# Expert stage of an attention-and-experts kernel: second product rounded in three parts, sum held transposed, norms spread over the next chunk

### What does this kernel compute?

```python
x = x + norm(attn1(norm(x)))          # 16 heads of 8 features, softmax over 256 keys
x = x + norm(ffn(norm(x)))

def ffn(x):
    h = layernorm(x, ln_g, ln_b)
    ...                                # 16 causal heads of 64 features, q and k of unit length
    h = layernorm(out @ Wo, ln_g, ln_b)
    gate = softmax(h @ gate_w + gate_b)                           # 8 experts, all of them used
    hid = gelu_tanh(einsum('bsd,edf->bsef', h, w1) + b1)          # 128 -> 512
    exp_out = einsum('bsef,efd->bsed', hid, w2) + b2              # 512 -> 128
    moe = einsum('bse,bsed->bsd', gate, exp_out)
    return layernorm(moe, ln_g, ln_b)
```

### Which lines change?

The second weights are split into a high and a low part of float32r, as the first ones were, and the second product becomes twelve products of 512 columns with the weights as the fixed operand, so that its result has features on the partitions and tokens in the columns. Gelu is written back to its PSUM bank; ScalarE copies it rounded into SBUF, and VectorE subtracts to get the low part. A bank is free once that subtraction is done. The gates are transposed once, go to DRAM and come back broadcast over the partitions, a row for each expert and chunk; VectorE adds the bias of the second layer and multiplies with the gate in one instruction, and GpSimd adds to the sum. The finished sum of a chunk is transposed on TensorE during the next chunk, and its norms are cut into six pieces that VectorE does between the next chunk's experts; GpSimd does their scale, shift and residual add. Weights are split during stage B, one expert's matrix in each of its 16 batches. The loops of stage C, and those of SyncE and GpSimd, are unrolled. Longer stretches of removed lines, which stand in the kernel above, are left out of the diff.

```diff
+        wqkvo_at = (nc.sbuf_base + 31) // 32 * 32
+        wqkvo = sb("wqkvo", [P, 4 * H2 * D2])
+        wq_sb, wk_sb, wv_sb = (wqkvo[:, i * H2 * D2:(i + 1) * H2 * D2] for i in range(3))
+        wo_sb = wqkvo[:, 3 * H2 * D2:].rearrange("p (k e) -> p k e", e=E)
...
-        w2_sb = sb("w2_sb", [P, NE * FC, E])
-        b2_sb = sb("b2_sb", [P, E])
+        w2_hi = sb("w2_hi", [P, NE * FC, E], F32R)
+        w2_lo = sb("w2_lo", [P, NE * FC, E], F32R)
...
-        hid = work[:, 0:2 * FC * CW].rearrange("p (a c t) -> p a c t", a=2, c=FC)
-        acc = sb("acc", [P, CT, P])
-        gch = sb("gch", [P, CT, NE])
-        gT = sb("gT", [P, CW])
+        gTs = hT
+        gB = work[:, STK // 2:STK // 2 + NE * CW].rearrange("p (e t) -> p e t", e=NE)
+        hid_hi = over("hid_hi", wqkvo_at, [P, 2, FC, CW], F32R)
+        hid_lo = over("hid_lo", shared_at, [P, 2, FC, CW], F32R)
+        tmpg = rr[:, :, :, :].rearrange("p a b s -> p a (b s)")
+        acc = sb("acc", [P, CW])
         fin = sb("fin", [P, 2, CT, P])
...
+        nrm = sq[:, :, :].rearrange("p a s -> p (a s)").rearrange("p (i d) -> p i d", i=CT)
+        hc_hi = sb("hc_hi", [P, 2, CW], F32R)
+        hc_lo = sb("hc_lo", [P, 2, CW], F32R)
...
+            def expert_weights(n):
+                if n >= 2:
+                    sp.wait_ge(w_lo, n - 1)
+                if n < NE:
+                    src = w1[n]
+                    dst = fin[:, n % 2, :, :].rearrange("p i d -> p (i d)")
+                else:
+                    src = w2[n - NE].rearrange("(c f) d -> f c d", f=P)
+                    dst = fin[:, n % 2, :, :]
+                sp.dma_start(dst, src).then_inc(s_w1[n % 2], 16)
...
+            for n in range(2 * NE):
+                expert_weights(n)
+
+            def gate_rows(ch, e):
+                if ch > 0:
+                    sp.wait_ge(c_gate, (ch - 1) * NE + e + 1)
+                row = gates_dram[e:e + 1, ch * CW:(ch + 1) * CW]
+                sp.dma_start(gB[:, e, :], row.broadcast_to([P, CW])).then_inc(s_gb[e], 16)
+
+            def store(ch):
+                sp.wait_ge(c_fin, ch + 1)
+                sp.dma_start(out_rows[:, ch * CT:(ch + 1) * CT, :], fin[:, ch % 2, :, :]).then_inc(s_out, 16)
+
+            gates_b = gates_dram.rearrange("e (h n p) -> h n e p", h=2, p=P)
+            sp.wait_ge(c_gt, 1)
+            for h in range(2):
+                sp.dma_start(gates_b[h], gTs[:, h * P:(h + 1) * P]).then_inc(s_gd, 16)
+            sp.wait_ge(s_gd, 32)
             for e in range(NE):
...
+                gate_rows(0, e)
+            for ch in range(1, NCH):
+                for e in range(NE):
+                    gate_rows(ch, e)
+                    if e == 6 and ch >= 2:
+                        store(ch - 2)
+            store(NCH - 2)
+            store(NCH - 1)
+            sp.wait_ge(s_out, 16 * NCH)
...
+            def expert_weights(n, rest_only):
+                raw = fin[:, n % 2, :, :].rearrange("p i d -> p (i d)")
+                if n < NE:
+                    hi, lo = w1_hi[:, n, :], w1_lo[:, n, :]
+                else:
+                    hi, lo = (w[:, (n - NE) * FC:(n - NE + 1) * FC, :].rearrange("p c d -> p (c d)") for w in (w2_hi, w2_lo))
+                pool.wait_ge(s_w1[n % 2], 16 * (n // 2 + 1))
+                if not rest_only:
+                    nc.gpsimd.tensor_tensor(hi, raw, one[:, :].broadcast_to([P, FF]), ALU.mult).then_inc(w_hi, 1)
+                    return
+                pool.wait_ge(w_hi, n + 1)
+                nc.gpsimd.tensor_tensor(lo, raw, hi, ALU.subtract).then_inc(w_lo, 1)
...
+            def c_split(ch):
+                src = hTres[:, ch * CW:(ch + 1) * CW]
+                pool.wait_ge(b_res, 2 * ch + 3)
+                if ch >= 2:
+                    pool.wait_ge(c_h, (ch - 1) * (NE * FC))
+                nc.gpsimd.tensor_tensor(hc_hi[:, ch % 2, :], src, one[:, :].broadcast_to([P, CW]), ALU.mult).then_inc(c_x_hi, 1)
+                pool.wait_ge(c_x_hi, ch + 1)
+                nc.gpsimd.tensor_tensor(hc_lo[:, ch % 2, :], src, hc_hi[:, ch % 2, :], ALU.subtract).then_inc(c_x, 1)
+
+            def c_add(s):
+                pool.wait_ge(c_gate, s + 1)
+                if s % NE >= 2:
+                    pool.wait_ge(c_acc, added(s) - 1)
+                nc.gpsimd.tensor_tensor(acc[:, :], acc[:, :], tmpg[:, s % 2, :], ALU.add).then_inc(c_acc, 1)
+
+            def c_affine(ch):
+                pool.wait_ge(c_nrm, ch + 1)
+                if ch >= 1:
+                    pool.wait_ge(c_fin, ch)
+                nc.gpsimd.tensor_tensor(nrm, tmp[:, :, :], gnat[:, 0:1, :].broadcast_to([P, CT, P]), ALU.mult).then_inc(c_mul, 1)
+                pool.wait_ge(c_mul, ch + 1)
+                nc.gpsimd.tensor_tensor(tmp[:, :, :], nrm, gnat[:, 1:2, :].broadcast_to([P, CT, P]), ALU.add).then_inc(c_aff, 1)
+
+            def c_result(ch):
+                pool.wait_ge(c_nrm2, ch + 1)
+                if ch >= 2:
+                    pool.wait_ge(s_out, 16 * (ch - 1))
+                nc.gpsimd.tensor_tensor(fin[:, ch % 2, :, :], nrm, xres[:, ch * CW:(ch + 1) * CW].rearrange(
+                    "p (i d) -> p i d", i=CT), ALU.add).then_inc(c_fin, 1)
+
...
+            for b in range(NB):
                 for p in range(NP):
...
+                    b_normalize(b, p, b > 0)
+                    if p in (2, 4):
+                        expert_weights(b, p == 4)
+                    if b == NB - 1 and p == 6:
+                        c_split(0)
...
+            for s in range(1, NCH * NE + 1):
+                if (s - 1) % NE >= 1:
+                    c_add(s - 1)
+                if s > NE and s % NE == 4:
+                    c_affine(s // NE - 1)
+                if s >= 2 * NE and s % NE == 0:
+                    c_result(s // NE - 2)
+                if s % NE == 3 and s // NE + 1 < NCH:
+                    c_split(s // NE + 1)
+            c_affine(NCH - 1)
+            c_result(NCH - 1)
...
-            def c_up(ch, e):
+            def c_up(s):
+                ch, e = s // NE, s % NE
                 if e == 0:
                     pe.wait_ge(c_x, ch + 1)
                 for c in range(FC):
-                    if e >= 1:
-                        pe.wait_ge(c_hid, ch * (NE * FC) + ((e - 1) * FC + c + 1))
-
+                    if s >= 1:
+                        pe.wait_ge(c_lo, (s - 1) * FC + c + 1)
                     for i, (w, h) in enumerate(((w1_hi, hc_hi), (w1_hi, hc_lo), (w1_lo, hc_hi))):
-                        last = nc.tensor.matmul(HB[c][:, :], w[:, e, c * P:(c + 1) * P], h[:, :],
+                        last = nc.tensor.matmul(HB[c][:, :], w[:, e, c * P:(c + 1) * P], h[:, ch % 2, :],
                                                 start=(i == 0), stop=(i == 2))
                     last.then_inc(c_h, 1)
 
...
+            def c_down(s):
+                e = s % NE
+                pe.wait_ge(c_lo, (s + 1) * FC)
+                if s >= 2:
+                    pe.wait_ge(c_gate, s - 1)
+                for c in range(FC):
+                    for i, (w, h) in enumerate(((w2_hi, hid_hi), (w2_hi, hid_lo), (w2_lo, hid_hi))):
+                        last = nc.tensor.matmul(EB[s % 2][:, :], w[:, e * FC + c, :], h[:, s % 2, c, :],
+                                                start=(c == 0 and i == 0), stop=(c == FC - 1 and i == 2))
+                last.then_inc(c_e, 1)
+
+            def c_turn(ch):
+                pe.wait_ge(c_acc, added(ch * NE + NE - 1))
+                if ch >= 1:
+                    pe.wait_ge(c_nrm, ch)
                 for i in range(CT):
...
+                    last = nc.tensor.transpose(TR[:, i * P:(i + 1) * P], acc[:, i * P:(i + 1) * P], ident[:, :])
+                last.then_inc(c_tr, 1)
+
+            def c_turn_gates():
+                pe.wait_ge(b_gate, NB)
+                for h in range(2):
+                    last = nc.tensor.transpose(TR[:, h * P:(h + 1) * P], gates[:, h * P:(h + 1) * P], ident[:, :])
+                last.then_inc(c_gt_ps, 1)
+
+            for s in range(NCH * NE):
+                c_up(s)
+                if s == 0:
+                    c_turn_gates()
+                if s >= 1:
+                    c_down(s - 1)
+                if s % NE == 1 and s > NE:
+                    c_turn(s // NE - 1)
+            c_down(NCH * NE - 1)
+            c_turn(NCH - 1)
...
+            def c_gelu_of(s, c):
+                act.wait_ge(c_h, s * FC + c + 1)
+                b1_at = R_B1 + s % NE * FC + c
+                nc.scalar.activation(HB[c][:, :], HB[c][:, :], ACT.Gelu_apprx_tanh,
+                                     bias=vcols[:, b1_at:b1_at + 1], scale=1.0).then_inc(c_gelu, 1)
+
+            def c_high(s, c):
+                act.wait_ge(c_gelu, s * FC + c + 1)
+                if c == 0 and s >= 2:
+                    act.wait_ge(c_e, s - 1)
+                nc.scalar.copy(hid_hi[:, s % 2, c, :], HB[c][:, :]).then_inc(c_hi, 1)
+
+            for s in range(NCH * NE):
+                for c in range(FC):
```

(155 more changed lines are left out.)

48 lines of the change are left out of this document (2 added, 46 removed).

### What did one profiled run look like?

The page is one execution under the profiler, slowest core; times in us unless marked ns, Lnnn a source line. Parts: engine busy times, 40 slices in busy tenths (PEclk is TensorE's granted clock), DMA queues, the critical chain, the costliest instruction groups (busy, mean ns, idle before and its releaser), DMA issues.

```text
span 1551.4 us, 34874 instructions
## 1 busy us (share of the span) xinstructions
PE 1448.5 (93%) x10596; PEld 1085.4 (70%) x10596; DVE 991.7 (64%) x4262; ACT 1062.3 (68%) x2890; POOL 303.5 (20%) x360
## 2 busy tenths in 40 slices
PE   2888988898899999999999999999899999999995
PEld 1666666665566666666666666666699899899895
DVE  2888988897677777777777777776314433442344
ACT  1888887888688888888888888887544444444342
POOL 3011001102333333333333333333200000000000
PEclk7999999999899999999999999999999999999998
DMA  4434444355200000000000000000000000000000
GB/s 92 62 51 51 51 58 53 41 61 113 83 1 1 0 0 0 0 0 0 0 0 0 0 0 0 0 0 1 1 1 7 8 0 7 8 7 0 8 7 7
DMA packets 45143, 30.21 MB, mean 19 GB/s; under 512 B 2412, under 2 KB 42662, under 8 KB 45094
## 3 DMA queue, kind: packets, MB, share of 16 engines
q1 hardware_dynamic: 45094, 29.67, 12.6%
HBM read 21.27 MB, written 8.39 MB: 19 GB/s over the span
## 4 chain that ended last, share of the span: by engine, by line
PE 74%; DVE 8%; DMA 7%; issue 4%; ACT 3%; SPq 2%; POOL 1%; DVEq 0%; ACTq 0%; POOLq 0%
PE bank L729 13%; PE bank L717 10%; PE bank L593 7%; PE bank L613 7%; PE bank L623 7%; DMA work<-qk_parts 6%; PE bank L583 5%; PE bank L636 4%; PE bank L574 4%; PE bank L575 4%; PE bank L604 4%; PE bank L602 3%; PE bank L466 2%; ACT shared L809 2%; SPq L241 2%
## 5 line engine op out<-in xcount | busy, mean ns | idle before, releaser
L949 ACT ACTIVATE work<-bank,vcols 128x512 f32<-128x512 f32 x256 | 172.4, 688 | 209.3 <-PE bank L717 207.5
L317 POOL TENSOR_TENSOR shared<-shared,rblk 128x384 f32<-128x384 f32 x256 | 211.9, 828 | 482.4 <-DVE rblk L1134 482.4
L729 PEld LDWEIGHTS bank<-w_sb,work 128*128 128x128 f32 x2048 | 237.0, 192 | 8.2 <-DVE acc L1223 3.3
L809 ACT ACTIVATE shared<-bank,nmax 128x256 f32<-128x256 f32 x512 | 216.5, 487 | 38.2 <-DVE nmax L1037 35.8
L729 PE MATMUL bank<-w_sb,work 128*128 128x128 f32 x2048 | 237.9, 275 | 2.0 <-DVE acc L1223 2.0
L1225 DVE SCALAR_TENSOR_TENSOR acc<-bank,gch,acc 128x128 f32<-128x128 f32 x224 | 63.1, 344 | 235.7 <-PE bank L729 235.3
L1037 DVE TENSOR_REDUCE nmax<-bank 128x2 f32<-128x512 f32 x256 | 174.4, 682 | 50.7 <-PE bank L456 50.3
L466 PE MATMUL bank<-ident,shared 128*128 128x128 f32 x1024 | 160.0, 279 | 9.9 <-ACT hTres L788 9.4
L1139 DVE COPY shared<-bank 128x384 f32<-128x384 f32 x256 | 142.1, 555 | 33.2 <-PE bank L613 33.2
L593 PE MATMUL bank<-sq,blockones 128*128 128x512 f32 x256 | 134.9, 609 | 1.8 <-ACT sq L859 1.6
L456 PE MATMUL bank<-work 96*128 (+1 forms) x512 | 101.4, 280 | 37.0 <-DMA work<-qk_parts 25.9
(11 more groups left out here) (156 smaller groups left out, 2756.5 us busy)
## 6 DMA issues: line engine op xcount, KB each, us to landing
work<-qk_parts SPq DMA_DIRECT2D x192, 64.0 KB
qk_parts<-shared SPq DMA_DIRECT2D x16, 384.0 KB, 2.5
xres<-in_L_attn_x SPq DMA_DIRECT2D x4, 512.0 KB, 6.4
fin<-in_L_ffn_w SPq DMA_DIRECT2D x8, 256.0 KB, 2.6
out<-fin SPq DMA_DIRECT2D x8, 256.0 KB, 2.3
wq_sb<-in_L_ffn_Wq SPq DMA_DIRECT2D x1, 512.0 KB
wk_sb<-in_L_ffn_Wk SPq DMA_DIRECT2D x1, 512.0 KB
wv_sb<-in_L_ffn_Wv SPq DMA_DIRECT2D x1, 512.0 KB
```

What stands on the lines that cost most here:

```text
L317: nc.gpsimd.tensor_tensor(pr, pr, rblk[:, p % 2, t, :].unsqueeze(2).broadcast_to([P, 3, P]), ALU.mult).then_inc(b_pn, 1)
L729: last = nc.tensor.matmul(EB[e % 2][:, i * P:(i + 1) * P], hid[:, e % 2, c, i * P:(i + 1) * P], w2_sb[:, e * FC + c, :], start=(c == 0), s ...
L809: last = nc.scalar.activation(prob[:, k % 4, i, :], SB[score_bank(k)][:, i * S:(i + 1) * S], ACT.Exp, bias=nmax[:, k % 4, i:i + 1], scale=1.0)
L949: nc.scalar.activation(hid[:, e % 2, c, :], HB[c][:, :], ACT.Gelu_apprx_tanh, bias=vcols[:, R_B1 + e * FC + c:R_B1 + e * FC + c + 1], scal ...
```

### How fast was the old version?

| | |
|---|---|
| time, median of 3 runs | 1557.58 us (1554.86 to 1558.97) |
| the profiled execution | 1553.16 us, span 1551.4 us |
| TensorE matmul busy | 1448.5 us, 93% |
| VectorE, ScalarE, GpSimd busy | 991.7, 1062.3, 303.5 us |
| mean granted TensorE clock | 0.978 of full |
| first product of stage C starts | at 1112.02 us |
| starts of first-layer products inside an expert | 0.235 us apart |
| last second-layer products (the row starts at 1528.04 and lasts 7.30) | end at 1535.3 us |

### What was predicted before the run?

The prediction took TensorE to bound the expert stage and summed 1557.6 - 49 (second product) - 8 (bias products and gate transposes, net) + 3 (tail) = 1503.6 us. It expected 1503 us, range 1493 to 1522.

### What happened to the run time?

Faster: a run takes 2.7% less time than it did.

The changed kernel takes 1516.75 us (median of four runs, 1508.61 to 1518.30), the kernel before 1558.28 in the same comparison; the ratio is 0.9726, with a 95% interval from 0.9687 to 0.9765. The time lies inside the range given, 13.8 us above the value named.

The account below looks back on a forecast made before the run.

Parts of the forecast that it names:

- The main cause: Expert stage: TensorE stays the limit; the second layer as twelve 512-column products takes an expert from 6.38 to 5.62 us, removing 49 us.
- ScalarE and VectorE kept up: Expert stage: per expert ScalarE needs 5.1 us, VectorE 3.45 us, up to 5.9 with a piece of the norms.
- the stage's sum: Expert stage: 49 us go with the cheaper second product, 8 us with bias products and gate transposes less the new transposes.
- A piece of the norms: VectorE in the expert stage: up to 2.4 us of short linked steps; a bank still comes free just in time.
- GpSimd's own load: GpSimd in the expert stage: an add and at most a pair of instructions of some 1.3 us each.
- the weight splits: Second attention: weight splitting moves into GpSimd's idle time; no time was added for it in the sum.
- The tail: Last chunk, last product to end: 16 us before, about 3 us more from a GpSimd add, a turn and slower adds.
- a slower outcome: Expert stage: the chain over four banks does not overlap, 6.8 us an expert, near 1580 us; slower by over 0.3% given 0.03.

### Why was the prediction right, and where 13 us went?

**The main cause held.** The forecast was that TensorE is what the expert stage waits for, and that twelve rounded products of 512 columns in place of sixteen plain ones take an expert from 6.38 to 5.62 us. It measured 5.56. The kernel before with this alone (the low part of the hidden rows left out, and all other engines' work as it was) went from 1558.12 to 1517.13 us, a gain of 41 us. The whole change, at 1516.75 us, brings as much. So the cheaper second product is the cause of the measured outcome. That the two times agree so closely is chance: each of the two kernels loses some 10 us of its expert stage to waits of its own, for different reasons.

**ScalarE and VectorE kept up, as forecast.** A gelu took 0.670 us and its rounding copy 0.614, 5.1 us an expert, and the subtraction that makes the low part 0.686. The gelu written back to PSUM was a little cheaper than the one into SBUF before (0.688). The Trainium skill has this in "ScalarE: Activation LUTs", under "Step-by-step: what each stage is for": the ScalarE path to PSUM is the faster one; the trace agrees, by 0.018 us.

**The step that failed is the stage's sum.** It said that 49 us go with the product and 8 with the bias products and gate transposes, 57 in all, since the pieces of the norms would leave each bank free just in time. The stage lost 47.6 us, 9.4 less. Behind this is a TensorE wait of 1.54 us, 1.8 with what follows it, in six of the eight chunks, 10.7 us together. A piece of the norms was taken at 2.4 us at most, twelve linked steps at 0.2 us. The piece with the first reciprocal root of a chunk took 5.2, since three of its steps lasted 0.96 to 1.29 us where alone they take 0.17. Each lasted until the GpSimd instruction beside it ended: one was GpSimd's add to the sum, two were its rounding of the next chunk's input. GpSimd's own load had been added up and found small, and its placement against VectorE had not been looked at. With that rounding one expert earlier, and VectorE's work untouched, the six waits were gone, the stage took 365.0 us, 58.3 less than before the change, and the kernel 1501.52. So the sum of 57 was right for a stage without that collision.

**Which instructions were held up.** The steps from SBUF to SBUF took up to 1.29 us beside a GpSimd instruction. The subtraction, with one of its two inputs in PSUM, kept its 0.686 us in the 43 cases in which one of GpSimd's expert-stage instructions ran beside it. The Trainium skill has the rule in "SBUF — State Buffer", under "Who interferes with whom": a VectorE instruction with two SBUF inputs contends with a GpSimd instruction that reads SBUF. One in a two-port mode, which a tensor_scalar can enter, contends with GpSimd as well, and whoever issues second is blocked for the whole instruction. One with at most one SBUF input outside those modes does not contend. The trace agrees, by these numbers; which mode the two tensor_scalar steps were in it does not show.

**The start of the stage was left out of the sum.** Of the weight splits it was said that they fit into GpSimd's idle time in the second attention, and they did: a batch took 43.19 us before and after. Not counted was the rounding of the first chunk's input, 2.3 us on GpSimd just ahead of the normalisation of the last pair of heads, where that is what TensorE waits for. It cost a wait of 1.83 us, after which the granted clock fell from full to half, and the stage began 5.0 us later after the last batch but one. With the rounding moved behind the last pair it began 40.6 us after that mark, as early as before the change (40.8), and the kernel took 1508.79 us. In the profile of another kernel, with each chunk's norms in one stretch, the same wait came without the fall and cost about 1 us.

**The tail was right.** Forecast was 3 us more, measured 3.5: 16.1 to 19.6 us from the last product to the end.

**The pieces of the norms earn their place, which the sum did not say.** It credited them with nothing. In the changed kernel, where the hidden banks wait for VectorE, the norms in one stretch kept TensorE waiting 8.8 us in each of seven chunks, and the one run took 1581.13 us, slower than before the change. In the kernel before with the rounded product alone, the norms in one stretch cost nothing by themselves: half the chunks, with that stretch ahead of them, took 45.7 us without a wait. Where VectorE after the norms also waited 2.7 us for their store, TensorE waited 2.2 us, its clock then stood at half for some 3.4 us, and the chunk took 49.8 us. Leaving the norms out brought the stage from 379.6 to 367.3 us. The changed kernel takes away this pair too, since there GpSimd writes what is stored and VectorE does not wait for it. The forecast of a slower outcome, 6.8 us an expert for want of overlap, did not come: with 5.56 us an expert the four banks overlap.

Added up, by the spans of the two profiles: the stage without the collision -58.3, the collision +10.7, the last batch and its clock +5.0, the tail +3.5, a later start of the last batches +1.8, in all -37.3, where the forecast was -54. By the medians the difference is 13 us and not 17, as the profiled execution of before was 4.4 us faster than its median. GpSimd's two roundings moved out of the way together gave 1498.97 us. What of the 1.8 us is more than scatter stays open. With the rounding moved, GpSimd's add still made one step of each root in seven chunks 1.29 us long; it held up nothing that TensorE waited for.

### What carries over to other kernels?

When a product gets cheaper, look at once for what it had hidden: here VectorE's norms in one stretch and the wait for their store behind them, nearly free at 6.38 us an expert, cost 12 us of the stage at 5.6. When work goes to an idle engine, ask beside what it will run, and not only how much there is: 2.3 us of GpSimd a chunk cost 1.8 us of TensorE because they met VectorE's chain of short steps from SBUF to SBUF, and nothing one expert earlier. And work put into the drain of a stage goes behind the last thing that the next engine is waiting for.

### What did the runs show of the hardware?

- A VectorE instruction of four elements a partition took 1.29, 0.96 and 1.15 us beside a GpSimd instruction that had started first, 0.17 without. The profile counts the blocked time as VectorE's busy time, not as idle with a releaser, so that no view of waits shows it: the mean of the second step of a root rose from 170 to 1153 ns.
- A short wait of TensorE can cost more than itself. After 1.83 us of wait in a stretch of small products the output product of the second attention took 6.15 and 6.09 us in two profiles, at a granted clock of half, and 3.84 without that wait; but one other profile had the wait and kept the 3.84.
- The rounded second product costs 0.23 us for 512 columns as the first layer's does, so both layers of an expert now cost the same 2.8 us.
